# Mixing the last group of an attention step in transposed pairs, with a new order of work in all groups

### Which function is being tuned?

```python
def _top_p_attention(X, W1, W2, W3):
    q = X @ W1.T @ W2.T
    k = X @ W3.T
    probs = softmax(q @ k.T, axis=-1)
    # keep, in each row, the largest entries until their sum reaches TOP_P = 0.9
    A = probs * mask
    return A / maximum(A.sum(-1, keepdims=True), 1e-12)

R = S + eye(N); R = R / R.sum(-1, keepdims=True)
Z = 0; Xf = X; Xa = X
for n in range(2):
    A = _top_p_attention(Xa, W1, W2, W3)
    Xf = R @ Xf
    Xa = A @ Xa
    Z = Z + Xf @ U1[n].T + Xa @ U2[n].T
h = layernorm(X + Z) * ln_g + ln_b
# fourth layer: x = x + weights(adj) @ (relu(layernorm(x + h)) @ W + B)
```

### What does the change do?

In the last group of both steps the four tiles are all transposed and copied first; the third and fourth copies go into the slots of the first two masked tiles (`turned_at`). Then `mix_pair` mixes two tiles at once: the vectors are the stationary operand, two transposed tiles (256 columns) the moving one, and the result stands transposed in PSUM. In step 0 the row sums are spread over the partitions by a matmul of ones with a diagonal, VectorE multiplies (`weigh_rest`), and q and k are projected from the result directly. In step 1 one copy takes both pairs, and VectorE applies the row sums after the matmul with U2. In all groups the row maximum of tile 0 of group g + 2 moves ahead of the update of the next group's candidate, the logits of that tile move ahead of the third mix, and exponentials, evaluations and scaled copies change their order on ScalarE.

```diff
@@ -200,11 +200,23 @@
 
         def turned_half(st, g, u):
 
-            return 0 if u % 2 and (g == NG - 2 or st == 0 and g == NG - 1) else N
+            return 0 if u % 2 and g >= NG - 2 else N
 
         def mixed_at(st, g, u):
 
-            return (u % 2) * CH if st and g == NG - 1 else turned_half(st, g, u)
+            return turned_half(st, g, u)
+
+        LEVELS = (NG - 1) * 5
+        ends = (LEVELS + 1,)
+
+        def turned_at(st, g, u):
+
+            if g == NG - 1 and u >= 2:
+                return e_at(st, g, u - 2)
+            return atT[:, (st * NB + g * GRP + u) % 2, :]
+
+        PAIR = 2 * P
+        diag, ones32, spread = junk[0][:, 0:GRP * P], junk[2][:, 0:P], junk[1][:, 0:GRP * P]
         flags, flagT = small(32), small(32)
         quad = small(4 * 32)
         flag_i = small(8, dt=I32)
@@ -366,11 +378,11 @@
                     used = max(n for n in range(2 * NB) if n % len(slots) == at)
                     sp.wait_ge(sg("a_turned"), used + 1)
                 elif at < 2 * GRP + 2:
-                    sp.wait_ge(sg("ax"), 2 * NB - 1 + at - 2 * GRP)
+                    sp.wait_ge(sg("ax"), 2 * NB - 2)
                 elif at < 2 * GRP + 5:
                     sp.wait_ge(sg("a_masked"), 2 * NB)
                 elif at < NB - 1:
-                    sp.wait_ge(sg("xa_out"), 2 * NB)
+                    sp.wait_ge(sg("z_end"), 1)
                 if j >= 4:
                     sp.wait_ge(sg(f"last_in{j % 4}"), j // 4 * 16)
                 load(dist[:, at, :], t["weights"][j * P:(j + 1) * P, :], f"last_in{j % 4}")
@@ -540,10 +552,10 @@
                 def turned(g, u):
                     n = st * NB + g * GRP + u
                     act.wait_ge(sg("a_turned"), n + 1)
-                    if n >= 2:
+                    if n >= 2 and not (g == NG - 1 and u >= 2):
                         act.wait_ge(sg("ax"), n - 1)
                     o = turned_half(st, g, u)
-                    nc.scalar.activation(atT[:, n % 2, :], ps[:, o:o + N], ACT.Copy).then_inc(sg("at_out"), 1)
+                    nc.scalar.activation(turned_at(st, g, u), ps[:, o:o + N], ACT.Copy).then_inc(sg("at_out"), 1)
 
                 def mixed(g, u):
                     n = st * NB + g * GRP + u
@@ -591,12 +603,10 @@
                         exps(1, 3)
                         for u in range(GRP):
                             evaluate_early(1, 0, u)
-                        evaluate_early(1, 1, 0)
                         exps(2, 0)
-                        evaluate_early(1, 1, 1)
-                        evaluate_early(1, 1, 2)
+                        for u in range(GRP):
+                            evaluate_early(1, 1, u)
                         exps(2, 1)
-                        evaluate_early(1, 1, 3)
                         continue
                     if not follows:
                         turned(g - 1, 0)
@@ -608,8 +618,8 @@
                         continue
                     turned(g - 1, 0)
                     exps(g + 1, 2)
+                    mixed(g - 1, 0)
                     evaluate(g, EVALS - 1)
-                    mixed(g - 1, 0)
                     exps(g + 1, 3)
                     turned(g - 1, 1)
                     evaluate_early(g + 1, 0, 0)
@@ -617,18 +627,18 @@
                     evaluate_early(g + 1, 0, 1)
                     turned(g - 1, 2)
                     evaluate_early(g + 1, 0, 2)
+                    mixed(g - 1, 2)
                     evaluate_early(g + 1, 0, 3)
-                    mixed(g - 1, 2)
+                    if next_too:
+                        exps(g + 2, 0)
                     turned(g - 1, 3)
                     evaluate_early(g + 1, 1, 0)
-                    if next_too:
-                        exps(g + 2, 0)
                     evaluate_early(g + 1, 1, 1)
                     mixed(g - 1, 3)
                     evaluate_early(g + 1, 1, 2)
+                    evaluate_early(g + 1, 1, 3)
                     if next_too:
                         exps(g + 2, 1)
-                    evaluate_early(g + 1, 1, 3)
                 if st == 0:
                     act.wait_ge(*stored(NB - 1))
                     copy(tail[:, 0:DONE], ps[:, 0:DONE], "x_first")
@@ -637,28 +647,21 @@
                 else:
                     copy(tail[:, 0:DONE], ps[:, 0:DONE], "x_last")
                     copy(zx2, ps[:, N:N + DONE], "zxa2")
-                    turned(NG - 1, 0)
-                    turned(NG - 1, 1)
-                    mixed(NG - 1, 0)
+                    for u in range(GRP):
+                        turned(NG - 1, u)
                     scaled(zb, zb, range(FRONT), "ln5", ACT.Identity)
-                    turned(NG - 1, 2)
-                    mixed(NG - 1, 1)
-                    turned(NG - 1, 3)
-                    mixed(NG - 1, 2)
+                    act.wait_ge(sg("ax"), 2 * NB)
+                    nc.scalar.activation(tail[:, DONE:N].rearrange("p (i c) -> p i c", i=2),
+                                         blocks(ps[:, N:N + 2 * CH], 2)[:, :, 0:PAIR],
+                                         ACT.Copy).then_inc(sg("x_end_out"), 1)
                     scaled(xb, pa, range(FRONT), "ln6", ACT.Relu)
-                    mixed(NG - 1, 3)
                     continue
-                turned(NG - 1, 0)
                 for u in range(GRP):
-                    if u + 1 < GRP:
-                        turned(NG - 1, u + 1)
-                    mixed(NG - 1, u)
-                if st == 0:
-                    copy(tail[:, DONE:N], ps[:, 0:CH], "x_rest")
-                    copy(qT[:, DONE:N], ps[:, N:N + CH], "q_rest")
-                    copy(kT[:, DONE:N], ps[:, N + CH:N + 2 * CH], "k_rest")
-
-            copy(tail[:, DONE:N], ps[:, 0:CH], "x_end")
+                    turned(NG - 1, u)
+                copy(spread, ps[:, N + 2 * CH:N + 3 * CH], "spread")
+                copy(qT[:, DONE:N], ps[:, N:N + CH], "q_rest")
+                copy(kT[:, DONE:N], ps[:, N + CH:N + 2 * CH], "k_rest")
+
             for c in range(3):
                 copy(h3T[:, c * CH:(c + 1) * CH], ps[:, (c + 1) * CH:(c + 2) * CH], "h3T", c + 1)
             scaled(zb, zb, range(FRONT, NB), "ln7", ACT.Identity)
@@ -910,6 +913,8 @@
                         pe.wait_ge(sg("e_ready"), n - 1)
                     if g:
                         pe.wait_ge(sg("e_ready"), n)
+                    if st and g == 0 and u == 1:
+                        pe.wait_ge(sg("xa_out"), NB)
                     for c in range(NCH):
                         o = half(g, u) + c * CH
                         rows = slice(c % 2 * DA, c % 2 * DA + DA)
@@ -923,9 +928,9 @@
                     if g == 0 and u == 0:
                         pe.wait_ge(sg("z_xa1" if st else "z_xf2"), 1)
                     pe.wait_ge(sg("a_masked"), n + 1)
-                    if st and g == NG - 1:
-                        if u:
-                            pe.wait_ge(sg("at_out"), n)
+                    if g == NG - 1:
+                        if u >= 2:
+                            pe.wait_ge(sg("at_out"), n - 1)
                     elif g >= NG - 2 and u >= 2:
                         pe.wait_ge(sg("xa_out"), n - 1)
                     elif g == NG - 2 and u == 1:
@@ -940,13 +945,20 @@
                 def mix_a(g, u):
                     n = st * NB + g * GRP + u
                     pe.wait_ge(sg("at_out"), n + 1)
-                    if st and g == NG - 1 and u >= 2:
-                        pe.wait_ge(sg("xa_out"), n - 1)
                     o = mixed_at(st, g, u)
                     for j in range(NB):
                         mm = nc.tensor.matmul(ps[:, o:o + D], atT[:, n % 2, j * P:(j + 1) * P], xa[:, j, :],
                                               start=(j == 0), stop=(j == NB - 1))
                     mm.then_inc(sg("ax"), 1)
+
+                def mix_pair(i, both):
+
+                    pe.wait_ge(sg("at_out"), st * NB + NB - GRP + 3 + i)
+                    o = N + i * CH
+                    for j in range(NB):
+                        mm = nc.tensor.matmul(ps[:, o:o + PAIR], xa[:, j, :], both[:, :, j * P:(j + 1) * P],
+                                              start=(j == 0), stop=(j == NB - 1))
+                    mm.then_inc(sg("ax"), 2)
 
                 if st == 0:
                     pe.wait_ge(sg("raw5_out"), 1)
@@ -981,9 +993,9 @@
                     mix_a(g - 1, 0)
                     logits(g + 1, 3)
                     for u in range(1, GRP):
-                        if u == GRP - 1 and g + 2 < NG:
+                        turn_a(g - 1, u)
+                        if u == 2 and g + 2 < NG:
                             logits(g + 2, 0)
-                        turn_a(g - 1, u)
                         mix_a(g - 1, u)
                     if g + 2 < NG:
                         logits(g + 2, 1)
@@ -1017,18 +1029,29 @@
                                               u2T[:, 1, :], start=True, stop=True)
```

(61 more changed lines are left out.)

### Where does the old version spend its time?

One profiled execution on the slowest core, in us unless ns is written; L12 is line 12 of the kernel. 1 busy time (PEld: TensorE's weight loads), 2 busy tenths in 40 slices (PEclk: granted clock), 3 DMA queues, 4 the chain that ended last, 5 costly groups with the idle time before them and its releaser, 6 DMA issues.

```text
span 1278.3 us, 11842 instructions
## 1 busy us (share of the span) xinstructions
PE 857.8 (67%) x3816; PEld 530.5 (42%) x3816; DVE 954.4 (75%) x2081; ACT 637.8 (50%) x728; POOL 40.0 (3%) x57
## 2 busy tenths in 40 slices
PE   3789767938998599976205756658521564765898
PEld 1233355415343344433003646646200353664743
DVE  6899997065768676577998989892798999989420
ACT  5500011024775576546477878723647687862610
POOL 0000000002810000000000000000000000000000
PEclk9989999976999699988557787889755788677899
DMA  8765100066011212120000000000000000120701
GB/s 321 309 248 201 56 0 34 0 273 254 1 66 66 82 79 87 66 113 19 0 0 1 1 1 1 1 1 5 0 1 0 1 1 1 67 99 34 291 5 33
DMA packets 18831, 90.08 MB, mean 70 GB/s; under 512 B 2544, under 2 KB 7888, under 8 KB 8400
## 3 DMA queue, kind: packets, MB, share of 16 engines
q1 hardware_dynamic: 18768, 89.34, 18.1%
HBM read 71.51 MB, written 17.83 MB: 70 GB/s over the span
## 4 chain that ended last, share of the span: by engine, by line
DVE 46%; PE 27%; ACT 14%; issue 6%; DMA 3%; DVEq 3%; SPq 0%; ACTq 0%
DVE matrix_parts L1476 5%; DVE matrix_parts L1594 5%; PE ps L881 4%; PE ps L1067 4%; DVE matrix_parts L1583 4%; ACT matrix_parts L566 3%; PE ps L690 3%; DVE matrix_parts L1373 3%; DVE s L1223 3%; ACT matrix_parts L564 3%; PE ps L947 3%; PE ps L916 2%; PE ps L937 2%; DVE matrix_parts L1227 2%; DVE matrix_parts L1691 2%
## 5 line engine op out<-in xcount | busy, mean ns | idle before, releaser
L916 PE MATMUL ps<-s 64*128 64x512 f32 x256 | 88.4, 826 | 157.3 <-ACT matrix_parts L537 114.2
L423 ACT ACTIVATE arena<-ps 128x512 f32<-128x512 f32 (+3 forms) x24 | 22.5, 952 | 188.2 <-PE ps L731 91.4
L564 ACT ACTIVATE matrix_parts<-matrix_parts 128x2048 f16<-128x2048 f32 x50 | 99.9, 1997 | 32.3 <-DVE matrix_parts L1650 18.9
L916 PEld LDWEIGHTS ps<-s 64*128 64x128 f32 x256 | 29.5, 247 | 202.3 <-ACT matrix_parts L537 130.3
L1373 DVE TENSOR_REDUCE matrix_parts<-ps 128x1 f32<-128x2048 f32 x32 | 73.1, 2288 | 48.0 <-PE ps L916 47.9
L937 PE MATMUL ps<-ident,matrix_parts 128*128 128x128 f32 x416 | 66.0, 328 | 56.9 <-DVE matrix_parts L1691 26.4
L690 PE MATMUL ps<-matrix_parts,s 128*128 (+1 forms) x372 | 87.9, 394 | 18.6 <-DVE matrix_parts L1227 13.7
L566 ACT ACTIVATE matrix_parts<-matrix_parts 128x2048 f16<-128x2048 f32 x50 | 99.4, 1989 | 0.0
L537 ACT ACTIVATE matrix_parts<-ps,matrix_parts 128x2048 f32<-128x2048 f32 x26 | 51.1, 1964 | 92.8 <-DVE matrix_parts L1373 85.5
L947 PE MATMUL ps<-pb,matrix_parts 128*128 128x128 f32 x512 | 76.6, 322 | 30.0 <-ACT matrix_parts L546 30.0
L947 PE MATMUL ps<-pa,matrix_parts 128*128 128x128 f32 x512 | 75.1, 318 | 30.0 <-ACT matrix_parts L546 30.0
(11 more groups left out here) (331 smaller groups left out, 1719.1 us busy)
## 6 DMA issues: line engine op xcount, KB each, us to landing
arena<-in_adj SPq DMA_DIRECT2D x26, 1024.0 KB, 4.9
matrix_parts<-in_adjT SPq DMA_DIRECT2D x16, 1024.0 KB, 7.2
matrix_parts<-layer_weights SPq DMA_DIRECT2D x16, 1024.0 KB, 4.8
layer_weights<-arena SPq DMA_DIRECT2D x12, 1024.0 KB, 3.8
layer_weights<-zb SPq DMA_DIRECT2D x4, 1024.0 KB, 3.8
zb<-in_adj SPq DMA_DIRECT2D x3, 1024.0 KB, 8.2
s<-in_adj SPq DMA_DIRECT2D x3, 1024.0 KB, 8.6
arena<-in_W SPq DMA_DIRECT2D x1, 1024.0 KB, 4.9
```

The costliest lines, as they stand in the source:

```text
L564: nc.scalar.activation(unread_relu, e, ACT.Relu, scale=-1.0, bias=t, accum_out=act_relu[:, u:u + 1]).then_inc(sg("act_sums"), 1)
L916: mm = nc.tensor.matmul(ps[:, o:o + CH], qT[rows, (g * GRP + u) * P:(g * GRP + u + 1) * P], kT[rows, c * CH:(c + 1) * CH], start=True, sto ...
```

### How long did it take before?

| | |
|---|---|
| median of 3 runs | 1286.19 us (1284.41 to 1288.38) |
| profiled execution, its own time | 1280.46 us |
| span of its profile | 1278.3 us |
| VectorE busy | 954.4 us (75%) |
| TensorE matmuls busy | 857.8 us (67%) |
| ScalarE busy | 637.8 us (50%) |
| granted TensorE clock, mean | 0.841 of full |

### Faster or slower?

Slower: a run takes 51.6% more time than it did.

The changed kernel takes 1949.05 us (median of 4 runs, 1946.51 to 1951.15) against 1285.3 us of the kernel before: a ratio of 1.5157, with a 95% interval of 1.5128 to 1.5187. The forecast was 1278.5 us, between 1272 and 1285.

A forecast was written before the change was run, and what follows sets the result against it. VectorE was taken to carry the chain through the groups, with TensorE and ScalarE alternating at each step's end. From 1286.2 us, 2.3 + 5.0 + 3.6 - 3.2 = 7.7 us saved gave 1278.5 us, between 1272 and 1285.

The forecast's parts named there:

- strongest case on the other side: Groups: the mix wait costs its full three microseconds in all four, group 0 gives nothing: about 1291 us; slower 0.06.
- End of step 0: Last group of step 0: less alternation, no transposes after the last mix; next logits at 885.4 instead of 887.68, 2.3 us saved.
- End of step 1: Last group of step 1: scaling starts at 1200.9, last product at about 1210.2 instead of 1215.23; 5.0 us saved.
- Groups: Groups of both steps: 3.6 us won after group 0 by the earlier row maximum, 3.2 us lost waiting for a mix.
- ScalarE's wait for the third mix: Groups 1 and 2, before the fourth evaluation: delays VectorE about 0.8 us per group, 3.2 us lost over four groups.
- the first group's gain: After group 0: masking nearly 4 us earlier, half lost to the next logits; about 1.8 us per step, 3.6 in all.

### Why was the prediction wrong?

**The main cause.** The changed kernel is 664 us slower because one group of tiles, the first of the second attention step, takes the program's slow search: 40 halvings of 3.8 us in each of four tiles, from 991 to 1676 us, while TensorE and ScalarE stand nearly idle (busy for 9.3 and 13.6 of 685 us). It is taken because the pair mixes round the last 512 vectors of the first step differently, so that in at least one row of that group the largest dropped and the smallest kept entry come out equal, and equality counts as undecided. Four kernels show it. With that comparison made strict, the change takes 1278.93 us and the search is gone. With the pairs alone, without the new order, it is there (1948.48 us); with the new order alone it isn't (1283.95 us). With those 512 vectors scaled by 1.000001 and all else equal it is gone (1284.81 us), so this equality is an accident of the low bits. Two more kernels leave out the other tests that an equality could trip, and keep the search (1950.25 and 1947.72 us). No run read the values themselves: that the pairs differ from single mixes by rounding alone is inferred, as they form the same sums in another form. Which row it is, and which of the pairs' roundings does it (the exchanged operands of the mix, the row sums spread by a matmul, or VectorE's product), was not tried.

**The step that failed.** The prediction added up durations and waits, and took for granted that the work itself stays the same. It said nothing of the branch on `undecided`, which stands in the kernel's text and whose other side could have been bounded from below by the profile before (4 tiles x 40 rounds x a pass of 2.35 us over a tile is 376 us). This term stood at nothing without a reason, and it cost about 670 us here. It saw that the last group's result is computed in another form, but not that another form means other low bits, and that these bits decide a branch. Its strongest case on the other side, a wait for a mix in four groups, gave 1291 us; the measured time is 658 us above that, and for a reason of another kind.

**The forecast of the durations and waits** can be judged on the kernel with the strict comparison, which has the whole change and no slow search. The change was to save 7.7 us; measured were a ratio of 0.9977 (0.9957 to 0.9996), about 3 us, and 1278.3 - 1274.2 = 4.1 us between the two profiled spans. That this kernel's 1278.93 us lie next to the forecast of 1278.5 us is luck: beside it the kernel before took 1283.8 us, and not the 1286.19 us from which the forecast started. VectorE's row maxima and maskings divide the span into stages. The rows give step 1 in this kernel, then in the kernel before: from the first row maximum to the first group's masking, from there to the masking of each next group, and from the last one's to the end (columns as in the section on the result).

```profile
887.29:985.70 98.41, 31.64 (x104) 12.73 (x100) 84.97 (x215) 57.73 (x57) 0.00 (x0) 0.64 0.00 1
985.70:1053.41 67.71, 37.72 (x224) 29.87 (x224) 59.62 (x181) 55.20 (x55) 0.00 (x0) 0.80 0.00 1
1053.41:1115.85 62.44, 38.07 (x208) 31.96 (x208) 55.13 (x178) 46.15 (x46) 0.00 (x0) 0.76 0.10 34
1115.85:1171.30 55.45, 33.26 (x228) 32.11 (x228) 49.11 (x152) 26.71 (x27) 0.00 (x0) 0.79 0.21 77
1171.30:1274.20 102.90, 89.65 (x328) 55.88 (x328) 36.99 (x100) 27.41 (x50) 0.00 (x0) 0.93 0.26 103
```

```profile
889.79:991.79 102.00, 32.27 (x104) 13.18 (x100) 85.10 (x216) 61.76 (x61) 0.00 (x0) 0.61 0.00 1
991.79:1056.35 64.56, 39.47 (x224) 31.36 (x224) 59.50 (x180) 49.76 (x51) 0.00 (x0) 0.82 0.00 1
1056.35:1116.69 60.34, 36.56 (x200) 31.93 (x200) 55.18 (x179) 46.91 (x46) 0.00 (x0) 0.75 0.10 36
1116.69:1172.23 55.54, 33.27 (x238) 31.93 (x237) 49.07 (x152) 26.87 (x27) 0.00 (x0) 0.81 0.22 77
1172.23:1278.30 106.07, 90.40 (x396) 58.76 (x396) 36.68 (x97) 28.55 (x54) 0.00 (x0) 0.93 0.26 99
```

- **End of step 0, forecast 2.3 us:** from the last group's first masking to the next step's first row maximum it is 887.29 - 854.91 = 32.4 us, against 889.79 - 855.40 = 34.4 before: 2.0 us, close to the forecast. The last group's first masking, in the kernel with the strict comparison and in the kernel before:

```profile
854.91 2.35 DVE L1714 SCALAR_TENSOR_TENSOR matrix_parts<-matrix_parts 128x2048 f32<-128x2048 f32 x1 [1.21 <-issue]
855.40 2.35 DVE L1691 SCALAR_TENSOR_TENSOR matrix_parts<-matrix_parts 128x2048 f32<-128x2048 f32 x1 [1.20 <-issue]
```

- **End of step 1, forecast 5.0 us:** the last lines give 106.07 - 102.90 = 3.2 us. The path was the one foreseen, but the part behind the scaled vectors was mis-sized. From the start of the scaling to that of the last product it takes 1211.10 - 1200.16 = 10.9 us; 9.3 were allowed. Part of it are the transposes of the scaled vectors: twelve blocks took 1.92 us in one go in the kernel before, and now they come in fours behind ScalarE's scaling, and the last four, which the product waits for, take 1.12 us (the granted clock is 0.50 from 1203 to 1206 us). The 24 matmul rows of the messages behind them (L1071) take 3.70 us, against 3.25 before.

```profile
1200.16 4.73 ACT L429 ACTIVATE pa<-residual,lnshift,lninv 128x128 f32<-128x128 f32 x12 [0.50 <-DVE lnshift L1169]
...
1204.94 1.12 PE L1059 MATMUL ps<-ident,pa 128*128 128x128 f32 x4 [0.42 <-ACT pa L429]
...
1207.56 3.70 PE L1071 MATMUL ps<-wbuf,arena 128*128 128x128 f32 x24
...
1211.10 20.77 PE L1090 MATMUL ps<-matrix_parts,zb 128*128 128x512 f32 x48
```

- **Groups, forecast a net gain of 0.4 us:** the first group won 3.6 us in step 1 (first lines), as the earlier row maximum let the next logits start sooner, but the two groups behind it lost 3.2 and 2.1 us. From the first row maximum to the last group's masking step 1 became 1.6 us longer, and step 0 0.3 us shorter. The kernel with the new order alone shows losses of the same kind behind the first group of step 1 (3.3 and 1.9 us). The forecast put 0.8 us in each of four groups down to ScalarE's wait for the third mix. In group 1 of both steps that wait isn't there: in step 0 the mix took 3.84 us and not the 6.56 of the kernel before, with TensorE less idle ahead of it, and 3.84 in step 1 too. There VectorE waits 1.55 us more for logits, an effect that the forecast had put at half of the first group's gain. In group 2 the wait is there and larger than forecast: ScalarE stands 1.34 us in step 0 and 2.70 in step 1 for the third mix, and VectorE then 1.66 and 2.84 us for ScalarE's evaluation. The lines show step 0, group 1, then group 2 of step 0 and of step 1, in the kernel with the strict comparison:

```profile
687.18 2.29 DVE L1396 TENSOR_REDUCE matrix_parts<-ps 128x1 f32<-128x2048 f32 x1 [1.55 <-PE ps L921]
...
711.11 1.99 PE L921 MATMUL ps<-s 64*128 64x512 f32 x8
714.88 3.84 PE L950 MATMUL ps<-pa,matrix_parts 128*128 128x128 f32 x32 [1.78 <-ACT matrix_parts L558]
...
785.02 0.37 ACT L566 ACTIVATE pb<-ps,matrix_parts 128x128 f32<-128x128 f32 x1 [1.34 <-PE ps L950]
789.38 0.16 DVE L1626 SCALAR_TENSOR_TENSOR matrix_parts<-matrix_parts 128x4 f32<-128x4 f32 x1 [1.66 <-ACT matrix_parts L578]
...
1100.98 0.37 ACT L566 ACTIVATE pa<-ps,matrix_parts 128x128 f32<-128x128 f32 x1 [2.70 <-PE ps L950]
...
1105.34 0.16 DVE L1626 SCALAR_TENSOR_TENSOR matrix_parts<-matrix_parts 128x4 f32<-128x4 f32 x1 [2.84 <-ACT matrix_parts L578]
```

That the new order is worth nothing by itself agrees with it: alone it measured a ratio of 1.0009 (0.9991 to 1.0026). The stages are read from one execution of each kernel, so differences of some tenths of a us carry nothing.

### What carries over to other kernels?

Before a change of form is priced by its schedule, look for branches that depend on data, find in the profile which side ran (here 32 maskings of 32), price the other side, and ask whether the change moves the bits that decide. A test that sends equality to the slow side depends on the last bits of everything before it: such a kernel's time holds for its inputs and its rounding, and not for its schedule alone, and a change of order and one of arithmetic should be timed apart.

### What did the runs show of the hardware?

With VectorE alone at work in the slow search, TensorE's granted clock is near its lower level (0.51 from 991 to 1676 us, where TensorE is busy for 9.28 of 685 us). In the kernel before, a mix that starts after 3.70 us of idle TensorE took 6.56 us at a granted clock of 0.56; in the kernel with the strict comparison the same mix, 1.78 us after other matmuls, took 3.84 us at 1.00. A duration of one trace is not a constant of the instruction: here the clock that TensorE was granted differed.
